# The high halves of the down weights in the expert blocks: ScalarE makes them behind the first two gate chunks

## What was changed

ScalarE's two pieces of `dw_high` leave the end of the block. The first now stands behind chunk 0 of the gate, the second behind chunk 1 and the SiLU of chunk 0. The two waits go with the first piece. The last block, where `dw_high` stood at chunk 4, has the new order too. No other engine's program is changed.

```diff
-            def dw_high(b, p):
-                act.wait_ge(dw_loaded[p], through(b, p, 48))
-                if not isinstance(b, int) or b >= 2:
-                    act.wait_ge(y_full, b - 1)
-                for cs in (slice(0, DV * D), slice(DV * D, DWW)):
-                    nc.scalar.activation(dw_s[:, p, 0, cs], raw_dw[:, p, cs], ACT.Copy).then_inc(dw_hi, 1)
+            def dw_high(b, p, half):
+                if half == 0:
+                    act.wait_ge(dw_loaded[p], through(b, p, 48))
+                    if not isinstance(b, int) or b >= 2:
+                        act.wait_ge(y_full, b - 1)
+                cs = slice(DV * D, DWW) if half else slice(0, DV * D)
+                nc.scalar.activation(dw_s[:, p, 0, cs], raw_dw[:, p, cs], ACT.Copy).then_inc(dw_hi, 1)
...
                     if c >= 1:
                         silu(b, p, c - 1)
+                    if c < 2:
+                        dw_high(b, p, c)
                     if c == ROWS_AT and more:
                         rows_hi(b + 1, 1 - p)
-                    elif c == ROWS_AT:
-                        dw_high(b, p)
                 if more:
                     for c in range(FCH - GA, FCH):
                         gu_high(b + 1, 1 - p, c)
-                    dw_high(b, p)
```

## What the kernel has to compute

```python
def step(acc, p):
    uw, ub, gw, gb, dw, db, w = p
    h = jax.nn.silu((xf @ gw.T + gb) * (xf @ uw.T + ub))
    return (acc + w[:, None] * (h @ dw.T + db), None)
# N = 4096 tokens, D = 256, F = 816, E = 8; w is zero for experts that a token did not pick
```

## The kernel as it stood

| | us |
|---|---|
| time, median of 3 runs (lowest, highest) | 1173.26 (1169.98, 1173.76) |
| the profiled execution's own time | 1170.31 |
| its span in the profile | 1168.5 |
| TensorE matmul busy (share of the span) | 1055.8 (90%) |
| ScalarE busy | 836.0 (72%) |
| VectorE busy | 820.5 (70%) |
| GpSimd busy | 737.3 (63%) |

### Profiler output for the unedited kernel

One profiled execution on the slowest core, in us unless ns is written; L12 is line 12 of the kernel. 1 busy time (PEld: TensorE's weight loads), 2 busy tenths in 40 slices (PEclk: granted clock), 3 DMA queues, 4 the chain that ended last, 5 costly groups with the idle time before them and its releaser, 6 DMA issues.

```text
span 1168.5 us, 29369 instructions
## 1 busy us (share of the span) xinstructions
PE 1055.8 (90%) x8776; PEld 966.2 (83%) x8776; DVE 820.5 (70%) x1930; ACT 836.0 (72%) x1988; POOL 737.3 (63%) x1037
## 2 busy tenths in 40 slices
PE   2877989898989898989899999999999999999994
PEld 2555878787878787878899999999999999999994
DVE  5376556566666656654888888888888888888871
ACT  5565858676767675854777778777887777777882
POOL 5344737263636354532477877878787888887885
PEclk9888999999999999989999999999999999999998
DMA  9790102020201011401532222225621254125510
GB/s 331 244 301 28 42 33 69 26 67 27 67 27 62 32 36 36 156 34 62 199 90 33 36 36 36 36 47 168 211 61 28 31 152 94 30 36 151 158 47 2
DMA packets 62772, 98.36 MB, mean 84 GB/s; under 512 B 9424, under 2 KB 52432, under 8 KB 61072
## 3 DMA queue, kind: packets, MB, share of 16 engines
q1 hardware_dynamic: 47648, 78.16, 21.0%
q0 software_dynamic: 15088, 19.75, 8.9%
HBM read 130.13 MB, written 37.50 MB: 143 GB/s over the span
## 4 chain that ended last, share of the span: by engine, by line
PE 33%; DVE 21%; ACT 20%; issue 19%; POOL 3%; DVEq 1%; DMA 1%; POOLq 0%; ACTq 0%; SPq 0%
PE bank L1255 7%; DVE gu_s L1182 7%; PE bank L1257 6%; PE bank L1256 6%; DVE gu_s L1175 5%; ACT hf L838 4%; PE bank L1348 3%; PE bank L1386 3%; PE bank L1379 3%; DVE ys L1211 2%; ACT sm L742 2%; PE bank L1358 2%; DVE hf L1195 2%; DVE sm L1031 2%; ACT ht L842 2%
## 5 line engine op out<-in xcount | busy, mean ns | idle before, releaser
L1255 PE MATMUL bank<-xt_h,gu_s 128*128 128x256 f32 (+1 forms) x1014 | 289.6, 286 | 6.0 <-DVE hf L1195 3.5
L634 POOL TENSOR_TENSOR ht<-hf,ht 128x256 fp32r<-128x256 f32 (+1 forms) x273 | 228.8, 840 | 91.7 <-ACT ht L842 80.7
L1256 PE MATMUL bank<-xt_l,gu_s 128*128 128x256 f32 (+1 forms) x1014 | 286.6, 283 | 0.0
L1257 PE MATMUL bank<-xt_h,gu_s 128*128 128x256 f32 (+1 forms) x1014 | 286.0, 282 | 0.0
L1182 DVE TENSOR_TENSOR gu_s<-raw_gu,gu_s 128x512 fp32r<-128x512 f32 (+1 forms) x273 | 193.6, 731 | 64.0 <-ACT gu_s L849 63.9
L1255 PEld LDWEIGHTS bank<-xt_h,gu_s 128*128 128x128 f32 (+1 forms) x1014 | 191.6, 189 | 6.8 <-DVE xt_l L1203 2.9
L1257 PEld LDWEIGHTS bank<-xt_h,gu_s 128*128 128x128 f32 (+1 forms) x1014 | 191.4, 189 | 0.0
L1256 PEld LDWEIGHTS bank<-xt_l,gu_s 128*128 128x128 f32 (+1 forms) x1014 | 190.8, 188 | 0.0
L831 ACT ACTIVATE gs<-bank,bias 128x256 f32<-128x256 f32 x234 | 110.4, 472 | 87.9 <-PE bank L1257 76.1
L646 POOL DMA_INDIRECT out_dram<-ys,dest x78 | 125.6, 1610 | 54.4 <-POOL ht L634 30.7
L742 ACT ACTIVATE sm<-sm,least 128x256 f32<-128x256 f32 x256 | 127.3, 501 | 35.1 <-DVE least L1031 34.5
(11 more groups left out here) (182 smaller groups left out, 2679.4 us busy)
## 6 DMA issues: line engine op xcount, KB each, us to landing
raw_gu<-in_gu_dram SPq DMA_DIRECT2D x39, 1648.0 KB
raw_dw<-in_dw_dram SPq DMA_DIRECT2D x39, 768.0 KB
xs_dram<-zrec SPq DMA_DIRECT2D x6, 1677.0 KB, 19.0
xr<-xs_dram SPq DMA_DIRECT2D x39, 258.0 KB
xwin<-xt_dram SPq DMA_DIRECT2D x8, 640.0 KB
raw_dw<-in_dw_dram SPq DMA_DIRECT2D x78, 64.0 KB
xg<-in_x_dram SPq DMA_DIRECT2D x8, 512.0 KB, 7.1
xt_dram<-xt SPq DMA_DIRECT2D x8, 512.0 KB, 3.7
```

The costliest lines, as they stand in the source:

```text
L634: nc.gpsimd.tensor_tensor(low, hf[0:m, ring(c), :], ht[0:m, p, 0, c, :].bitcast(F32), ALU.subtract).then_inc(h_split, 1)
L1255: nc.tensor.matmul(dst, lhs[0], rhs[0], start=start, stop=False)
L1256: nc.tensor.matmul(dst, lhs[0], rhs[1], start=False, stop=False)
L1257: return nc.tensor.matmul(dst, lhs[1], rhs[0], start=False, stop=stop)
```

## On the chip

The kernel now needs 0.55% more time.

The time after is 1178.57 us, median of 5 runs (1177.36 to 1179.37), against 1173.26 us before; the ratio is 1.0055, with a 95% interval of 1.0042 to 1.0068. The ratio is not the quotient of the two medians, which would be 1.0045, so the kernel became slower by 5 to 6.5 us.

The account below looks back on a forecast made before the run. TensorE was taken as nearly full in the expert blocks, its down product waiting for GpSimd's last low piece of the down weights. A delay of 0.2 us in about 37 blocks, 8 us, gave 1173 + 8 = 1181 us, range 1170 to 1195.

Parts of the forecast that it names:

- the cost in every block: Expert blocks: the down product starts later behind GpSimd's chain of low pieces, 0.2 us in about 37 blocks, 8 us.
- nothing to gain at the end of a block: Block end: relieving ScalarE there cannot shorten GpSimd's chain, because ScalarE ends up waiting for TensorE anyway.
- the first copy fits the idle time ahead of gate chunk 1: ScalarE, behind gate chunk 0: the 1.045 us copy fits 0.95 us idle to within 0.1 us; h chunk 0 stays put.
- the second copy pushes chunk 2 and the high half of h chunk 1: ScalarE, behind gate chunk 1: the 0.830 us copy finds no idle time and pushes following work by 0.6 to 0.8 us.
- GpSimd starts 0.2 us late on the low half of h chunk 1: GpSimd's chain: ScalarE's later high half delays it some 0.2 us, passed on to the down product in about 37 blocks.
- the way in which its delay could vanish: GpSimd's pieces fall differently against VectorE's work: 0.3 us saved per block pays for the 0.2 us, about 1170 us.

## Review

### Why the prediction was right on the time and wrong on the cause

The forecast was 1181 us, slower, in a range of 1170 to 1195 us. The time, 1178.57 us, lies in it, but the reason given was not the reason: the cost in every block, on which the forecast was built, hardly appeared, and a one-time loss of about the same size, which the prediction did not have, took its place. That the number came out near is luck.

**The main cause.** The first piece of ScalarE's copy waits for the block's down weights, and with it in front of gate chunk 1 all of ScalarE's later work in block 0 waits, too. SyncE's program loads the down weights of block 0 only after the dense part of the kernel, and issued them at 560.65 us, behind two bias loads; ScalarE stood idle for 6.01 us until 565.58 us. Block 0 became 6.13 us longer, and no later block made this up. With the old order put back in block 0 alone the kernel took 1172.98 us, where the kernel before, run beside it, took 1172.14 us, a ratio of 1.0016; with the new order in block 0 alone it took 1178.48 us, a ratio of 1.0067, against 1.0055 for the whole change. TensorE's granted clock does not explain it: its mean in block 0 was 1.00 (2.4 GHz throughout) before and 0.84 with the whole change (part of it at 1.2 GHz), but with the old order put back it was 0.89, and the block took 14.84 us, against 14.69 us before. Before, the copy stood at the end of the block, at 571.51 us, when the load had landed. The prediction weighed the copies' durations and places in a block of the steady stretch, and not the wait that moved along with the first of them. The Trainium skill, page "DMA: Bandwidth & Descriptors", section "Rules for kernel authors", says to issue a DMA early and to wait on its semaphore late; this trace agrees: the change moved a wait from 571.51 us to about 559.6 us while the load behind it was issued no earlier, and it cost 6.13 us.

**Step: nothing to gain at the end of a block, for ScalarE waits for TensorE there anyway. Right.** ScalarE is free sooner there, and then waits for TensorE: in the block shown below 2.09 us ahead of the first gate chunk, where it was 0.42 us.

**Step: the first copy fits the idle time ahead of gate chunk 1. Right for the steady blocks; in block 0 this copy is the one that waits.** In the block shown below, chunk 1 starts 1.43 us after chunk 0 in both kernels (906.91 and 908.34 us before, 914.37 and 915.80 us after).

**Step: the second copy pushes chunk 2 and the high half of h chunk 1 by 0.6 to 0.8 us. Right in kind, too large.** Counted from gate chunk 0 of its block, gate chunk 2 starts at 3.36 us (2.86 before), and the high half of h chunk 1 at 4.15 us (3.67 before): 0.5 us.

**Step: GpSimd starts 0.2 us late on the low half of h chunk 1, its chain of low pieces of h and of the down weights passes this on, and the down product waits 0.2 us longer in 37 blocks, 8 us (37 times 0.2 us is 7.4 us). This step failed, and it carried the whole sum.** The piece started 0.10 us late and lasted 1.10 instead of 1.19 us, so the next one started when it always had. Lines of ScalarE, VectorE (DVE) and GpSimd (POOL) from the timeline of one block after, with those in between left out:

```profile
914.37 0.47 ACT L831 ACTIVATE gs<-bank,bias 128x256 f32<-128x256 f32 x1 [2.09 <-PE bank L1257]
914.74 1.05 ACT L857 ACTIVATE dw_s<-raw_dw 128x1024 fp32r<-128x1024 f32 x1
915.80 0.47 ACT L831 ACTIVATE gs<-bank,bias 128x256 f32<-128x256 f32 x1
...
916.99 0.83 ACT L857 ACTIVATE dw_s<-raw_dw 128x768 fp32r<-128x768 f32 x1
917.73 0.45 ACT L831 ACTIVATE gs<-bank,bias 128x256 f32<-128x256 f32 x1
...
918.52 0.42 ACT L842 ACTIVATE ht<-hf 128x256 fp32r<-128x256 f32 x1
...
918.70 0.81 DVE L1182 TENSOR_TENSOR gu_s<-raw_gu,gu_s 128x512 fp32r<-128x512 f32 x1
...
919.01 1.10 POOL L634 TENSOR_TENSOR ht<-hf,ht 128x256 fp32r<-128x256 f32 x1
920.07 0.73 POOL L625 TENSOR_TENSOR dw_s<-raw_dw,dw_s 128x256 fp32r<-128x256 f32 x1
...
921.65 1.18 POOL L625 TENSOR_TENSOR dw_s<-raw_dw,dw_s 128x256 fp32r<-128x256 f32 x1
```

and lines of the timeline of the same block of the kernel before, for the counts from gate chunk 0:

```profile
906.91 0.48 ACT L831 ACTIVATE gs<-bank,bias 128x256 f32<-128x256 f32 x1 [0.42 <-PE bank L1257]
...
909.77 0.47 ACT L831 ACTIVATE gs<-bank,bias 128x256 f32<-128x256 f32 x1
...
911.21 0.83 DVE L1182 TENSOR_TENSOR gu_s<-raw_gu,gu_s 128x512 fp32r<-128x512 f32 x1
...
912.60 0.73 POOL L625 TENSOR_TENSOR dw_s<-raw_dw,dw_s 128x256 fp32r<-128x256 f32 x1
```

Before, GpSimd's piece of h chunk 1 started at 911.45 us, 4.54 us after gate chunk 0, and the next piece at 912.60, 5.69 us after it; after the change these are 919.01, 4.64 us, and 920.07, 5.70 us. The last piece of the chain starts at 7.26 us before (914.17) and at 7.28 us after (921.65). The block is typical: as medians of blocks 4 to 36 the piece of h chunk 1 starts at 4.55 us before and 4.65 us after and lasts 1.19 and 1.10 us, and the last piece of the chain starts at 7.27 and 7.29 us. TensorE's wait for this last piece, ahead of the down product, grew from 13.6 to 15.1 us in 34 blocks, by 1.5 us and not by 7. The prediction had named the way in which its delay could vanish, GpSimd's pieces falling differently against VectorE's work, but as a gain of 0.3 us in a block; what came was 0.09 us, just enough to make up the delay. From the last gate chunk of block 4 to that of block 25 it is 318.56 us before and 319.08 us after: 0.5 us in 21 blocks, 0.02 us in each. With the new order in block 0 alone, so with the old one in all of these blocks, it is 318.85 us.

What stays open is the last 0.3 to 3.4 us that the kernel with the old order in block 0 alone took beyond the kernel before. Its waits of 0.65, 0.27 and 0.28 us for the down weights of blocks 2, 3 and 28 are a part of it; the cause of the rest is not shown. Issuing the first down weights 1.9 us earlier cut ScalarE's wait from 6.01 to 4.31 us and block 0 by 1.74 us in the trace, but the kernel took 1177.85 us, a ratio of 1.0054, in which this gain does not show.

### What to carry to other kernels

When an instruction moves ahead in an engine's fixed order, its waits move with it: check what it waits for in the first passes of the loop, where loads are issued late, and not only in the steady stretch, whose slack says nothing of the start. A one-time wait of 6 us costs as much as 0.15 us in each of 39 blocks; a list of markers block by block, before against after, tells the two apart at once, and putting the old order back in one block tests it.

### What the runs showed of the hardware that was not expected

GpSimd's subtraction that makes the low half of h chunk 1 kept its end rather than its duration beside VectorE's subtraction (line 1182): in the block shown above it started 0.10 us later, lasted 1.10 instead of 1.19 us, and let the next piece start 5.70 instead of 5.69 us after gate chunk 0. Both times it began while VectorE's subtraction ran, at 911.21 to 912.04 us before and at 918.70 to 919.51 us after, and ended 0.60 us behind it. In blocks 4 to 36 it began so in 31 of 33 blocks, before as after, and ended 0.59 to 0.61 us behind VectorE's subtraction in every one; in the two others it took 0.73 to 0.74 us. The Trainium skill, page "SBUF — State Buffer", section "SBUF: two separate sides", describes a pair of ports that VectorE and GpSimd share and that one of them holds for a whole instruction while the other is blocked, among others when VectorE's instruction has two SBUF inputs and GpSimd's reads SBUF, as both subtractions do here. A piece that waits for such a lock keeps its end when it starts a little later, which agrees with the trace; that the 0.60 us are less than the 0.73 us of a piece on its own stays open, and no run here took VectorE's subtraction away.
